# Eight-core delta-rule and local-attention kernel: zero-tile multiplies, 64x64 doubling products, merged gate projections

## The chip, the cores and the metric

The program runs on the 8 cores of one Trainium2 chip, on two dies of four cores. Each core computes a quarter of one of two sequences. The cores exchange nothing. The metric is device time in microseconds of the slowest core; the profile is of the slowest core too, but the trace holds all eight.

## The reference

Everything is float32; the input is 2 sequences of 2048 tokens and 256 channels. The first half is a layer of delta-rule attention with 4 heads of 64 channels, mixed with a moving average:

```python
q, k, v = (short_conv(x @ W, conv) for W, conv in ...)      # kernel size 4, then silu
beta, gamma, mix = sigmoid(x @ Wb), sigmoid(x @ Wdec), sigmoid(short_conv(x @ Wmix) + bias)
attn = where(strict_lower, -(k_beta @ k.T), 0)              # chunks of 32 tokens
attn = inverse of (I - attn) by forward substitution        # unit lower triangular
u, w = attn @ v, attn @ k_beta
for each chunk:                                             # state S: 64 x 64 a head
    u_adj = u - w @ S
    o = q @ S + tril(q @ k.T) @ u_adj
    S = S + k.T @ u_adj
ema[t] = gamma[t] * ema[t-1] + (1 - gamma[t]) * v[t]        # gamma: one value a head
o = rms_norm((1 - mix) * o + mix * ema); x = layernorm(x + o @ Wo)
```

Then come two layers, each of local attention (8 heads, windows of 128 tokens, rotary positions) and a gated feed-forward part with exact gelu, and a last layer norm.

## The kernel before, in words

A core works through 8 *pairs* of 128-token windows, w = 0 to 7, for the delta-rule state. Pairs 0 to 3 only carry the state forward; from pair 4 (`FULL_FROM`) on the queries and the mix gate are computed too, and from window 9 on there are outputs. These feed the two later layers, of which the core computes its own 4 windows and the few before them.

Each pair goes through five stages, written as Python generators, and each letter of an engine's order string takes one piece of one stage: P projections, A convolutions and moving average (`averages`), M products of keys and queries (`products`), D doublings, E recurrence and output (`end`); f, a, m, o are front, attention, feed-forward and closing norm of the later layers. The strings ORDER_PE, ORDER_DVE, ORDER_ACT and ORDER_POOL are fixed tables, one per engine, and set the order of all its work. Between engines there are semaphores alone.

*Projections.* Products go into a ring of two PSUM banks (`proj`, tiles a_projected): k, v, g, q, b. L479 multiplies transposed tokens (xT) by weights. For the decay gate g the four columns of Wdec are first copied to 256 columns (wdecw), so that the product comes out already spread over channels; ScalarE takes its tanh (L948) and VectorE makes gam from it (L744). For beta (L513) the tokens are the stationary operand and 4 columns stream; for the mix gate (L510, pairs 4 to 7) the 4 columns are stationary.

*Doublings.* A pair's inverse (L602 marks its end: the products X12 that join two halves of 64 tokens) is made by block doubling in 5 levels. The buffers S0, R and Sx hold for 8 head-and-window blocks m the diagonal blocks of the inverse so far, half of the columns in `firsts`, half in `seconds`. In each level TensorE transposes the firsts (L581) and multiplies masked lower blocks by the seconds (L585, 32x32 results); ScalarE copies both results to SBUF (L1045: 512 columns to TG, L1047: 256 columns to G1); TensorE forms the second product (L593, 128x64 stationary, 128 columns); VectorE subtracts it from the seconds (L851) into the next buffer, in the next level's column order, while GpSimd copies the firsts (L1156). L833 (VectorE) masks the lower blocks for the next level.

*Recurrence.* L616, L626, L634, L643, L647, L654 and L673 are its products, L525 and L562 the transposes and products of M.

*Tokens and weights* come by DMA at the start; xT in 8 parts, one a pair.

## Time and profile before

| what | value |
|---|---|
| median of 3 runs | 537.13 us (536.58 to 586.98) |
| profiled execution, its time | 537.14 us |
| its span, core 1, the slowest | 535.2 us |
| spans of the 8 cores | 527.9 to 535.2 us |
| mean granted TensorE clock of the cores | 0.964 to 0.980 |
| busy: TensorE, VectorE, ScalarE, GpSimd | 474.4, 370.3, 312.0, 245.4 us |

The time of an execution is a little longer than the slowest core's span. Busy time of TensorE counts a multiply from its start to the end of its pipeline, so several short ones overlap. The granted clock of 1.00 is 2.4 GHz, 0.50 is 1.2 GHz. The trace of the other cores is read with the same views as that of core 1. The recorded run of 586.98 us is far from the other two.

### The profile page before, as it was taken

How to read it: one execution, taken by the hardware profiler on the slowest of the kernel's cores; microseconds unless marked ns; L12 is line 12 of the kernel's file. 1: busy time of each engine (PE TensorE's matmuls, PEld its weight loads, DVE VectorE, ACT ScalarE, POOL GpSimd, SP SyncE). 2: the span in 40 equal slices, each digit the busy share in tenths (PEclk: the TensorE clock that was granted, in tenths of full speed). 3: DMA queues.
4: the chain of work that ended last, by engine and by line, in shares of the span. 5: the costliest groups of instructions: out<-in, count | busy, mean ns of one | idle time of the engine just before them, and what ended most of it. 6: DMA issues, size and time to landing. Idle time of an engine off the chain costs nothing.

```text
span 535.2 us, 14989 instructions; the slowest of 8 cores (527.9 to 535.2 us)
## 1 busy us (share of the span) xinstructions
PE 474.4 (89%) x5611; PEld 351.4 (66%) x5611; DVE 370.3 (69%) x1037; ACT 312.0 (58%) x810; POOL 245.4 (46%) x337
## 2 busy tenths in 40 slices
PE   7898999989988867888888898999999999999964
PEld 6776676766766655654565576776777766867853
DVE  2758668796897689655678657777678687594532
ACT  1776877869896394534553356656556555655401
POOL 1227444464553346657659342463455353454121
PEclk9889999999998599999999899999999999999888
DMA  7773000000000002100000800000000000000000
GB/s 154 165 191 114 29 2 2 2 2 2 2 3 1 4 1 67 41 9 2 2 2 1 322 2 1 2 1 1 3 2 0 4 1 2 1 10 4 11 10 10
DMA packets 18266, 15.87 MB, mean 30 GB/s; under 512 B 9150, under 2 KB 17044, under 8 KB 18196
## 3 DMA queue, kind: packets, MB, share of 16 engines
q1 hardware_dynamic: 17108, 14.65, 9.8%
q8 instruction: 45, 0.74, 0.6%
q10 hardware_dynamic: 1088, 0.27, 0.3%
q14 instruction: 25, 0.20, 0.1%
HBM read 14.40 MB, written 0.52 MB: 28 GB/s over the span
## 4 chain that ended last, share of the span: by engine, by line
PE 33%; issue 12%; POOL 8%; DVE 5%; ACT 2%; POOLq 0%; DVEq 0%; ACTq 0%
PE a_projected L1530 8%; PE a_Q L1654 4%; PE a_Q L1666 4%; PE a_Z L1654 3%; POOL f_rc L2029 2%; PE a_turned L1564 2%; PE a_Q L1618 2%; PE a_turned L1576 2%; PE a_Q L1591 2%; POOL f_qk L2035 1%; PE a_Q L1603 1%; PE a_projected L1541 1%; PE a_Z L1657 1%; POOL a_rn L1131 1%; POOL a_ro L1166 1%
## 5 line engine op out<-in xcount | busy, mean ns | idle before, releaser
L1940 ACT ACTIVATE f_E<-f_masked,f_nmax 128x192 f32<-128x192 f32 (+1 forms) x88 | 38.9, 444 | 15.8 <-DVE f_nmax L1751 15.6
L479 PE MATMUL a_projected<-a_xT,a_wA 128*128 128x256 f32 x160 | 44.4, 419 | 2.3 <-DMA a_wA<-in_Wk_dram 2.2
L1530 PE MATMUL a_projected<-r_wqkv,f_xT 128*128 128x512 f32 x80 | 40.4, 632 | 2.5 <-ACT f_xT L1896 2.5
L2024 POOL TENSOR_TENSOR f_rn<-f_rf,r_nhalf 128x8 f32<-128x8 f32 x24 | 40.2, 1673 | 2.0
L2029 POOL TENSOR_TENSOR f_rc<-f_rc,f_rs 128x512 f32<-128x512 f32 x24 | 30.4, 1268 | 14.2 <-DVE f_rs L1737 13.9
L479 PEld LDWEIGHTS a_projected<-a_xT,a_wA 128*128 128x128 f32 x160 | 30.9, 206 | 8.2 <-DMA a_xT<-in_xT_dram 2.4
L1751 DVE CUSTOM_DVE_ANT_0 f_masked<-r_mask,a_turned 128x192 f32<-128x192 f32 (+1 forms) x88 | 27.1, 349 | 13.0 <-PE a_turned L1564 12.8
L1045 ACT ACTIVATE a_TG<-a_Q 128x512 f32<-128x512 f32 x40 | 24.0, 600 | 18.0 <-PE a_Q L585 17.4
L1904 ACT ACTIVATE f_sq<-a_projected 128x512 f32<-128x512 f32 (+1 forms) x24 | 14.3, 597 | 32.8 <-PE a_projected L1530 27.0
L1530 PE MATMUL a_projected<-f_wqkv,f_xT 128*128 128x512 f32 (+1 forms) x68 | 32.3, 597 | 0.1
L593 PE MATMUL a_Q<-a_TG 128*64 128x128 f32 x160 | 26.7, 292 | 6.2 <-ACT a_G L1047 5.5
L1764 DVE TENSOR_SCALAR f_E<-f_E,f_rsum 128x192 f32<-128x192 f32 (+1 forms) x88 | 29.6, 378 | 1.6
L2022 POOL TENSOR_SCALAR f_rf<-f_ss 128x8 f32<-128x8 f32 x24 | 6.1, 256 | 51.5 <-DVE f_ss L1713 51.3
L593 PE MATMUL a_Q<-a_G,a_TG 128*64 128x128 f32 x160 | 27.2, 295 | 0.0
L1770 DVE COPY f_ET<-a_turned 128x384 f32<-128x384 f32 (+1 forms) x44 | 22.5, 511 | 6.5 <-PE a_turned L1576 6.2
L1823 DVE SCALAR_TENSOR_TENSOR f_uT<-a_Z,r_bias,f_gel 128x128 f32<-128x128 f32 (+1 forms) x50 | 14.4, 338 | 18.0 <-PE a_Z L1654 9.4
L593 PEld LDWEIGHTS a_Q<-a_TG 128*64 128x64 f32 x160 | 17.4, 142 | 13.9 <-ACT a_TG L1045 9.4
L2041 POOL TENSOR_SCALAR f_ve<-f_mv 128x1 f32<-128x1 f32 x10 | 2.3, 229 | 51.9 <-DVE f_mv L1797 51.8
L2035 POOL TENSOR_TENSOR f_qk<-f_rc,f_rn 128x512 f32<-128x512 f32 x24 | 25.6, 1066 | 0.9
L1960 ACT ACTIVATE f_gel<-a_Q,r_bias 128x128 f32<-128x128 f32 (+1 forms) x50 | 14.8, 363 | 16.8 <-PE a_Q L1654 16.7
L1530 PEld LDWEIGHTS a_projected<-r_wqkv,f_xT 128*128 128x128 f32 x80 | 14.2, 196 | 14.8 <-issue 10.9
L1576 PE MATMUL a_turned<-r_ident,f_E 128*128 128x128 f32 (+1 forms) x132 | 21.4, 270 | 1.6 <-DVE f_E L1764 1.4
(230 smaller groups left out, 1426.0 us busy)
## 6 DMA issues: line engine op xcount, KB each, us to landing
a_xT<-in_xT_dram SPq DMA_DIRECT2D x8, 256.0 KB, 9.0
r_wqkv<-in_wqkv_dram SPq DMA_DIRECT2D x1, 1536.0 KB, 9.7
f_wqkv<-in_wqkv_dram SPq DMA_DIRECT2D x1, 1536.0 KB
r_w<-in_w_dram SPq DMA_DIRECT2D x1, 1364.0 KB
f_w<-in_w_dram SPq DMA_DIRECT2D x1, 1364.0 KB
r_X<-in_x_dram SPq DMA_DIRECT2D x1, 896.0 KB, 9.4
r_rope<-in_rope_dram SPq DMA_DIRECT2D x1, 896.0 KB, 11.7
r_w<-in_w_dram SPq DMA_DIRECT2D x1, 640.0 KB
```

Source lines behind the costliest of these rows:

```text
L479: mm = pe.matmul(proj.bank(w, x)[:, f * T2:(f + 1) * T2], tile[:, k, :], xT[:, k, tokens], start=(k == 0), stop=(k == 1))
L593: mm = pe.matmul(second[half(e), of_pair(b)], TG[:, b * P + e * HP:b * P + (e + 1) * HP], G[:, of_pair(b)], start=True, stop=True)
L1045: act.activation(TG[:], Q[0][:], ACT.Copy).then_inc(*TG_ready.by(w, i))
L1530: mm = pe.matmul(bank[rows_in_front(l, w), :], xT[:, k, given_columns(l, w, w * W + 1 - k)], wqkv[l][:, k, part * INNER:(part + 1) * INNER ...
L1576: mm = pe.transpose(T[:, columns(l, w, i * W)], shares[own, i * W:(i + 1) * W], ident[own, own])
L1654: mm = pe.matmul(bank[:, columns(l, w, i * W)], w1[l][:, k, cols], zT[:, k, rows(l, w)], start=(k == 0), stop=(k == 1))
L1751: low = dve.tensor_tensor_reduce(masked[g % 2][own, j, :], mask[own, kind, j, :], S[j][own, (g % 2) * BAND:(g % 2 + 1) * BAND], 1.0, 3e38, ...
L1764: share = dve.tensor_scalar(E[g % 2][own, j, :], E[g % 2][own, j, :], rsum[own, h:h + 1], None, ALU.mult)
L1940: e = act.activation(E[g % 2][own, j, :], masked[g % 2][own, j, :], ACT.Exp, scale=-1.0, bias=nmax[own, h:h + 1], accum_out=psum_e[own, h: ...
L2024: pool.tensor_tensor(rn[:, part, :], rf[:, part, :], nhalf[:, 0:FH], ALU.pow).then_inc(*rn_ready.by(l, w, part))
L2029: pool.tensor_tensor(rc[:, part, :], rc[:, part, :], rs[:, part, :], ALU.add).then_inc(*rot_summed.by(l, w, part))
L2035: pool.tensor_tensor(qk[:, part, :].rearrange("p (h d) -> p h d", h=FH), rc[:, part, :].rearrange("p (h d) -> p h d", h=FH), along(rn[:, p ...
```

## The change

Four things are changed.

1. *Zero-tile multiplies.* ORDER_PE has two new letters, x and y (47 and 40 of them). Each takes the next bank of a ring (x: the ring of M's transposes, then F0 of the later layers; y: H1 of the later layers), waits until its last readers are done, and issues two 128x128 multiplies of a tile of zeros into it. Before the ring's first use a letter issues nothing.
2. *Doubling products.* The columns of firsts and seconds alternate instead of lying in two halves (`side_of`), and the next level's order is a rotation of a block's columns (`rotated`). The first products are laid more densely, so that TG has 384 columns and G1 has 128, and the second product is made of 64x64 tiles with 64 columns, into two PSUM banks; the subtraction is one instruction for each bank.
3. *Gate projections.* Wmix, Wdec and Wb lie in one stationary tile wH, at column offsets 32, 64 and 96; one product h gives all three. ScalarE takes tanh of its decay and beta rows into bd; TensorE transposes bd for beta, and multiplies it with `spread`, a 0/1 matrix, which copies each decay row to the 64 channels of its head (use s). VectorE reads beta and gam from PSUM. The order of ring uses is k, v, h, s, q.
4. The transposes of s2 (raw) no longer wait for s1 and ema; the order tables of all engines are new.

```diff
-        p_uses = [(w, x) for w in range(PAIRS) for x in (("k", "v", "g", "q", "b") if full(w) else ("k", "v", "g", "b"))]
+        p_uses = [(w, x) for w in range(PAIRS) for x in (("k", "v", "h", "s", "q") if full(w) else ("k", "v", "h", "s"))]
...
         ORDER_PE = (
-            "PPPPPPPPPPPMPPPMMMPPMPPPPPMMPMEMPMPPPDMDMPDPMDMPDPMDMDMPDMDMPPDEDPDEMPEDPMDEMPEMDEDEMPPEPEMDMDPDMDPE"
+            "xxyyyxPxxxyxxMyyxxxxPyPxxPyPxyPxxxPPxPPyxPxPxyMyPMPPMMMPPMMPPMPPPMPDMDMEMDPDMPDMPDMDPMDPDMDMPDEMDEP"
...
+        def side_of(tile, d):
+            return tile[:].rearrange("p (m d) -> p d m", d=2)[:, d]
...
+        def rotated(tile, d):
+            return tile[:].rearrange("p (m d c) -> p m d c", d=2, c=QP)[:, :, d]
...
-                yield from project(w, "g", [wdecw[:, :, f * P:(f + 1) * P] for f in range(2)])
+                    pe.wait_ge(heads_placed, 1)
+                yield from project(w, "h", [wH[:]])
+                yield
+                if w == 0:
+                    pe.wait_ge(spread_ready, 1)
+                pe.wait_ge(*bd_ready(w))
+                pe.wait_ge(*prem_ready(w))
+                for b in range(2):
+                    mm = pe.transpose(proj.bank(w, "h")[:, T2 + b * P:T2 + (b + 1) * P], bd[g][:, of_pair(b)], ident[:])
+                mm.then_inc(*beta_turned.by(w))
+                for read in proj.last_read(w, "s"):
+                    pe.wait_ge(*read)
+                for f in range(2):
+                    mm = pe.matmul(proj.bank(w, "s")[:, f * T2:(f + 1) * T2], spread[:, f, :], bd[g][:], start=True, stop=True)
+                mm.then_inc(*proj.full.by(w, "s"))
...
-                    for b in range(2):
-                        for e, G in enumerate((TG[:, 2 * P:4 * P], G1[:])):
-                            mm = pe.matmul(second[half(e), of_pair(b)], TG[:, b * P + e * HP:b * P + (e + 1) * HP],
-                                           G[:, of_pair(b)], start=True, stop=True)
+                    for c in range(2):
+                        for r in range(2):
+                            for e, G in enumerate((TG[:, 2 * P:3 * P], G1[:])):
+                                mm = pe.matmul(second_of[r][half(e), c * HP:(c + 1) * HP], TG[half(r), c * P + e * HP:c * P + (e + 1) * HP],
+                                               G[half(r), c * HP:(c + 1) * HP], start=True, stop=True)
...
+            def idle_in(rings):
+
+                while True:
+                    ring = next((ring for ring in rings if ring.full.signalled < len(ring.uses)), rings[-1])
+                    i = ring.full.signalled
+                    if i > 0:
+                        for read in ring.free_for(i):
+                            pe.wait_ge(*read)
+                        for _ in range(2):
+                            pe.matmul(ring.banks[i % len(ring.banks)][:, 0:P], warm[:], warm[:], start=True, stop=True)
+                    yield
...
-                dve.tensor_scalar(gam[:], gth[g][:], 0.5, 0.5, ALU.mult, ALU.add).then_inc(*gam_ready.by(w))
+                dve.tensor_scalar(gam[g][:].rearrange("p f k -> p (f k)"), proj.bank(w, "s")[:], 0.5, 0.5, ALU.mult, ALU.add)\
+                    .then_inc(*gam_ready.by(w))
...
-                    dve.tensor_tensor(next_order(buffer(g, i + 1), i, 1), as_next(seconds(buffer(g, i)), i),
-                                      as_next(second, i), ALU.subtract).then_inc(*R_ready.by(w, i))
+                    for r in range(2):
+                        made = dve.tensor_tensor(rows_of_pairs(rotated(buffer(g, i + 1), 1), r),
+                                                 rows_of_pairs(by_head(side_of(buffer(g, i), 1)), r),
+                                                 second_of[r].rearrange("p (c j x) -> p c j x", c=2, j=2), ALU.subtract)
+                    made.then_inc(*R_ready.by(w, i))
...
-                    act.activation(TG[:], Q[0][:], ACT.Copy).then_inc(*TG_ready.by(w, i))
+                    act.activation(TG[:], Q[0][:, 0:3 * P], ACT.Copy).then_inc(*TG_ready.by(w, i))
```

Three places of TensorE's row. First the start, pairs 0 and 1, before:

```order
L479 MATMUL a_projected1<-a_xT,a_wA 128x256 [waits a_wv]
L479 MATMUL a_projected1<-a_xT,a_wA 128x256 x3
L479 MATMUL a_projected0<-a_xT,a_wdecw 128x256 [waits a_pre,a_decay_folded]
L479 MATMUL a_projected0<-a_xT,a_wdecw 128x256 x3
L513 MATMUL a_projected1<-a_wbeta,a_xT 128x4 [waits a_heads,a_pre]
L513 MATMUL a_projected1<-a_wbeta,a_xT 128x4 x3
L479 MATMUL a_projected0<-a_xT,a_wA 128x256 [waits a_gth,a_xT_loaded1]
L479 MATMUL a_projected0<-a_xT,a_wA 128x256 x3
L479 MATMUL a_projected1<-a_xT,a_wA 128x256 [waits a_bth]
```

and now (wH is the merged gate tile, bd its tanh):

```order
L483 MATMUL a_projected0<-a_xT,a_wH 128x256 [waits a_pre,a_heads_placed]
L483 MATMUL a_projected0<-a_xT,a_wH 128x256
L506 MATMUL a_projected0<-r_ident,a_bd0 128x128 [waits a_prem,a_bd]
L506 MATMUL a_projected0<-r_ident,a_bd0 128x128
L511 MATMUL a_projected1<-a_bd0,a_spread 128x256 [waits a_pre]
L511 MATMUL a_projected1<-a_bd0,a_spread 128x256
L483 MATMUL a_projected0<-a_xT,a_wA 128x256 [waits a_beta,a_xT_loaded1]
L483 MATMUL a_projected0<-a_xT,a_wA 128x256 x3
L483 MATMUL a_projected1<-a_xT,a_wA 128x256 [waits a_gam]
```

The gates' products are fewer, two transposes and the 0/1 product stand in their place, and the keys and values of pair 1 wait for VectorE's beta and gam where they waited for ScalarE's two tanh before.

Second the last level of pair 5, before (Q and turned are PSUM tiles):

```order
L663 MATMUL a_Z<-r_ident,a_o31 128x128 [waits a_o3T,a_om,a_o3]
L663 MATMUL a_Z<-r_ident,a_o31 128x128
L673 MATMUL a_Z<-a_woA,a_o3T1 128x256 [waits a_xs,a_folded,a_o3T]
L673 MATMUL a_Z<-a_woA,a_o3T1 128x256
L581 MATMUL a_Q0<-r_ident,a_Sx 128x128 [waits a_L,a_C,a_R]
L581 MATMUL a_Q0<-r_ident,a_Sx 128x128
L585 MATMUL a_Q0<-a_Sx,a_KK1 32x32
```

and, behind 15 more rows of L585 and transposes and products of the next pair (L525, L562), its second product, before:

```order
L593 MATMUL a_Q1<-a_TG 64x128 [waits a_G1,a_TG]
L593 MATMUL a_Q1<-a_G1,a_TG 64x128
L593 MATMUL a_Q1<-a_TG 64x128
L593 MATMUL a_Q1<-a_G1,a_TG 64x128
L616 MATMUL a_Z<-a_St,a_tT10 128x128 [waits a_om,a_xs,a_S,a_kq_turned]
```

and now:

```order
L668 MATMUL a_Z<-r_ident,a_o31 128x128
L691 MATMUL a_turned1<-r_zeros 128x128 [waits a_em,a_vb]
L691 MATMUL a_turned1<-r_zeros 128x128
L691 MATMUL a_turned1<-r_zeros 128x128 [waits a_em,a_vb]
L691 MATMUL a_turned1<-r_zeros 128x128
L678 MATMUL a_Z<-a_woA,a_o3T1 128x256 [waits a_xs,a_folded,a_o3T]
L678 MATMUL a_Z<-a_woA,a_o3T1 128x256
L598 MATMUL a_Q0<-a_TG 64x64 [waits a_G1,a_TG]
L598 MATMUL a_Q0<-a_G1,a_TG 64x64
L598 MATMUL a_Q1<-a_TG 64x64
L598 MATMUL a_Q1<-a_G1,a_TG 64x64
```

The output product L678, which stood ahead of the level's first products (L581, L585), now stands behind them with two pieces of zero multiplies ahead of it, and the second product has eight multiplies of 64 columns (four are shown) in two banks where it had four of 128 in one.

Third the end of the row, now; before it ended with the L1666 group, here L1690:

```order
L1690 MATMUL a_Q1<-f_w2_1,f_uT 128x256 [waits f_u_ready]
L1690 MATMUL a_Q1<-f_w2_1,f_uT 128x256
L691 MATMUL a_projected0<-r_zeros 128x128 [waits f_qT]
L691 MATMUL a_projected0<-r_zeros 128x128
L691 MATMUL a_projected0<-r_zeros 128x128 [waits f_qT]
L691 MATMUL a_projected0<-r_zeros 128x128
L691 MATMUL a_Z<-r_zeros 128x128 [waits f_u_ready]
```

Behind the last real multiply stand 12 pieces, of which the first ones are shown.

## Rows read from the trace of the kernel before

**Rows 1.** The page of core 1: busy times; granted clock in 40 slices.
```profile
PE 474.4 (89%) x5611; PEld 351.4 (66%) x5611; DVE 370.3 (69%) x1037; ACT 312.0 (58%) x810; POOL 245.4 (46%) x337
...
PEclk9889999999998599999999899999999999999888
```

**Rows 2.** Windows, core 0: us; busy PE, PEld, DVE, ACT, POOL; clock, DMA.
```profile
57.95:161.63 103.68, 94.61 (x1591) 70.32 (x1588) 85.53 (x180) 84.00 (x218) 51.47 (x76) 1.00 0.01 3
161.63:189.55 27.92, 21.11 (x383) 16.05 (x383) 21.89 (x52) 18.48 (x49) 12.77 (x18) 0.88 0.01 2
...
252.83:527.90 275.07, 250.32 (x2308) 184.19 (x2304) 183.53 (x626) 138.99 (x371) 117.76 (x140) 0.97 0.06 19
```

**Rows 3.** The same view of cores 1, 2, 3 (two rows) and 5.
```profile
166.64:196.97 30.33, 24.60 (x382) 19.02 (x383) 21.96 (x52) 18.38 (x49) 12.36 (x18) 0.72 0.01 2
...
160.84:191.87 31.03, 24.45 (x382) 18.96 (x383) 21.88 (x52) 18.48 (x49) 12.76 (x18) 0.72 0.01 2
...
167.19:196.30 29.11, 22.13 (x382) 16.96 (x383) 21.88 (x52) 18.47 (x49) 12.77 (x18) 0.83 0.01 2
...
259.58:532.90 273.32, 248.47 (x2308) 183.51 (x2304) 183.57 (x626) 139.06 (x371) 117.73 (x140) 0.98 0.06 19
...
255.29:528.10 272.81, 247.74 (x2308) 182.41 (x2304) 183.55 (x626) 139.12 (x371) 117.72 (x140) 0.98 0.06 19
```

**Rows 4.** Timeline of core 1's last 18 us.
```profile
517.73 3.59 PE L1654 MATMUL a_Q<-f_zT,f_w 128*128 128x128 f32 x16 [0.82 <-DVE f_zT L1813]
...
521.15 1.95 PE L1654 MATMUL a_Z<-f_zT,f_w 128*128 128x128 f32 x16
...
526.09 3.02 PE L1666 MATMUL a_Q<-f_w,f_uT 128*128 128x256 f32 x12 [0.55 <-ACT f_gel L1964]
...
533.05 0.33 SPq L2097 DMA_DIRECT2D out_dram<-f_y  x1
```

**Rows 5.** Groups by form, core 1: count, busy us, mean ns, idle before.
```profile
L479 PE MATMUL a_projected<-a_xT,a_wA 128*128 128x256 f32 x160 | 44.4, 419 | 2.3 <-DMA a_wA<-in_Wk_dram 2.2
...
L479 PE MATMUL a_projected<-a_xT,a_wdecw 128*128 128x256 f32 x64 | 17.7, 412 | 2.4 <-ACT a_pre L934 2.4
...
L1045 ACT ACTIVATE a_TG<-a_Q 128x512 f32<-128x512 f32 x40 | 24.0, 600 | 18.0 <-PE a_Q L585 17.4
...
L525 PE MATMUL a_turned<-r_ident,a_s 128*128 128x128 f32 x78 | 16.4, 319 | 3.4 <-DVE a_s L779 2.9 <-DVE a_qk L813 0.4
L1723 DVE TENSOR_TENSOR f_rc<-a_projected,f_tab 128x512 f32<-128x512 f32 x23 | 15.7, 681 | 0.1
...
L1047 ACT ACTIVATE a_G<-a_Q 128x256 f32<-128x256 f32 x40 | 15.5, 386 | 0.0
...
L866 DVE TENSOR_TENSOR a_St<-a_St,a_Z 64x128 f32<-64x128 f32 x32 | 9.1, 284 | 7.5 <-PE a_Z L654 7.2
L513 PE MATMUL a_projected<-a_wbeta,a_xT 128*128 128x4 f32 x64 | 9.0, 264 | 0.5 <-ACT a_pre L934 0.5
...
L851 DVE TENSOR_TENSOR a_Sx<-a_R,a_Q 128x256 f32<-128x256 f32 x16 | 6.7, 418 | 10.5 <-PE a_Q L593 10.4
...
L510 PE MATMUL a_projected<-a_xT,a_wmix 128*4 128x256 f32 x16 | 4.1, 379 | 0.0
...
L744 DVE TENSOR_SCALAR a_gam<-a_gth 128x512 f32<-128x512 f32 x8 | 3.3, 412 | 0.0
```

**Rows 6.** TensorE's timeline and chain, core 1: start, duration, what.
```profile
16.36 3.69 PE L479 MATMUL a_projected<-a_xT,a_wA 128*128 128x256 f32 x16
...
158.31 0.44 PE L581 MATMUL a_Q<-r_ident,a_R 128*128 128x128 f32 x2
158.68 0.35 PE L585 MATMUL a_Q<-a_R,a_L 64*32 64x32 f32 x32
...
166.64 0.68 PE L602 MATMUL a_Q<-a_R,a_KK 64*64 64x64 f32 x16 [1.10 <-DVE a_R L851]
...
243.64 0.67 PE a_Q L593 x8
```

237 lines of the change are left out of this document (113 added, 124 removed).

## The prediction

> **What bounds the kernel now.** I read the page's busy times first, then the same stretch of the program on several cores, then single levels of the doubling, then the last ten microseconds.
>
> The page of core 1 (span 535.2 us, time 537.14 us, so 1.9 us lie around the span) has TensorE busy 89% of the span, the others 46 to 69%, and a granted clock that is at 9 tenths nearly everywhere and at 5 tenths in one slice [rows 1]. The reader is to see that TensorE leads, and that somewhere its clock is halved (1.2 instead of 2.4 GHz).
>
> Next I cut the run where the inverse of a pair is finished (L602, once per pair). The program then shows itself as nearly deterministic. From the end of pair 0 to that of pair 4 core 0 takes 103.68 us, and every other core the same within 0.05. TensorE is busy 94.6 us of it (91%), VectorE 85.5, ScalarE 84.0 [rows 2]: TensorE first, the others close. From pair 4 to pair 5 the cores differ, and they differ as their clocks do: 27.92 us at a mean clock of 0.88, 29.11 at 0.83, 30.33 and 31.03 at 0.72 [rows 2, 3]. TensorE is busy only 21 to 25 us of these, so this stretch is bound by the chain between engines, and a half clock stretches the chain's TensorE part. Core 0's 27.92 us hold 3.35 us of missing clock (0.12 of 27.92), core 2's 31.03 hold 8.7; so 5.3 us of missing clock cost 3.1 us, 0.58 us each. At full clock the stretch would take 27.92 - 0.58 x 3.35 = 26.0, from core 3's row 29.11 - 0.58 x 4.95 = 26.2; I use 26.1.
>
> The last part, from pair 7 to the end, is the feed-forward and local-attention part and takes 275.07 us on core 0, 273.32 on core 3, 272.81 on core 5 [rows 2, 3]. The three differ in how many of two short half-clock stretches they had: two, one, none. These cost 2.26 us together. A third, before the end, is on all cores: a group of 16 multiplies takes 3.59 us where the next group of 16 takes 1.95 [rows 4], 1.6 us more; with what follows it, 1.7.
>
> **The change, part by part**, each term against core 1's 535.2 us.
>
> *Zero-tile multiplies.* Of the 87 new letters 36 issue something (the others come before their ring's first use): 12 pieces after pair 4's inverse and before pair 6's, two further on, 22 in the last part, 12 of these behind the last real multiply. If they hold the clock everywhere, core 1 gains 4.2 us between pairs 4 and 5 and 4.0 in the last part; but core 3, at 532.9 us, gains only 3.0 and 2.2, and then is the slowest, at 527.7. So the slowest core falls by 7.5 us at most. I take three quarters, -5.6: a filler waits for a bank to be free and cannot stand everywhere, and the start of the program, where half clock also appears, has none that acts. Bounds 0 and -7.5.
> Their own price: a piece is four 128-column instructions, at 1.95/16 us each 0.49 us [rows 4]; 12 pieces are 5.9 us, in a stretch in which TensorE is idle 6.8 us of 27.9. I take +0.7, bounds 0 and +5.9. The waits in front of them are for readers of a bank (em, vb, mixs); behind each is queued the next product of the doubling, for which ScalarE and VectorE wait, so a reader that is late costs there. The 12 pieces at the end are 5.9 us from 529.1; the last store is issued until 533.4 and the program ends at 535.2 [rows 4], so they just fit; at half clock they would end at 541 (+5.7).
>
> *Gate projections.* TensorE loses the wide decay product (17.7 us in 64 instructions), the beta product (9.0) and the mix product (4.1), 30.8 us [rows 5]. It gains, per pair, 4 instructions of the merged product and 4 of the 0/1 product at 44.4/160 = 0.28 us, and 2 transposes at 16.4/78 = 0.21: 8 x (8 x 0.28 + 0.42) = 21.1 us [rows 5]. Net -9.7 us, of which 7.5 fall between pairs 0 and 4, since the mix product was only in pairs 4 to 7 and all projections are done by then. There TensorE is 91% busy and VectorE 82%, so I let two thirds through: -5.0, bounds -9.7 and 0.
> VectorE's gam now reads PSUM: 0.41 us becomes about 0.68 (L1723, same width, from PSUM) [rows 5], 8 x 0.27 = 2.2 us, mostly beside other work: +0.5, bounds 0 and +2.2.
> New waits: TensorE waits for ScalarE's tanh before it can transpose, and the next pair's key projection stands behind it, with ScalarE waiting for that; the bank of the value projection is now held until VectorE's gam. In the middle other letters lie between. At the start nothing does: pair 1's projections run now from 16.4 to 20.0 us [rows 6], and the value half would wait until VectorE has done the taps of pair 0. I take +1.0, bounds -1 and +3.
>
> *The doubling level.* The two ScalarE copies shrink from 512 and 256 columns to 384 and 128. They take 600 and 386 ns, so 0.84 ns a column, and each loses 0.107 us: -0.214 a level [rows 5]. VectorE's subtraction is split in two; it takes 0.42 us now, and the nearest row for half of it is the 64x128 addition at 0.284 [rows 5], so +0.15 a level. The second product goes from 8 instructions of 128 columns to 16 of 64 columns on 64x64 tiles. The trace has this form already: 16 instructions of L602 take 0.68 us, and the 8 of L593 take 0.67 [rows 6]. So 0. Sum -0.06 a level, 40 levels: -2.4 if the level's chain were all; since four of five intervals are shared with TensorE's load, -1.5, bounds -8.6 (only ScalarE counts) and +6.0 (only VectorE counts).
> One rule speaks for more here: the Trainium skill, TensorEngine Tiling (Array Packing), Theoretical Speedup, gives up to 4x where both small dimensions are at most 64, against 2x for one. By it the product would halve to 0.34 us; it is a rival below.
> Operands of the transposes and of the first product are now read at every second element, by TensorE and by GpSimd, and the masking products of VectorE are written with gaps. No row of this trace has such a read on TensorE; VectorE's subtraction, which writes runs of 2 elements at the first level and of 32 at the last, takes 0.42 us at all of them [rows 5]. Bound from below 0; from above a doubling of the 0.44 and 0.35 us of these two steps [rows 6]. I take 0, because each element is still 4 bytes in the same order. The Trainium skill, SBUF — State Buffer, Door 1, says that two hits in a 16-byte line suffice for full rate; a step of two fp32 elements gives just that, and no row here shows it.
> The raw transposes no longer wait for s1 and ema: a wait fewer, taken into the -1.5.
>
> **Sum**: -5.6 + 0.7 - 5.0 + 0.5 + 1.0 - 1.5 = -9.9. Span 525.3, with 1.9 around it **527.2 us**. The profiled time, 537.14, is the median of before (537.13), so nothing is to be converted. That is 1.8% less; 2% (10.7 us) is about what a measurement of this kernel tells from no change.
>
> **Rivals.**
> 1. *The clock is not held* (the change doesn't do what it says): new idle places open where no filler stands, since TensorE now has less real work. For: the start has drops of its own, the new order moves every gap. Against: fillers stand where three drops are. Time: 527.2 + 5.6 = 532.8.
> 2. *Stage one is bound by the chain, not by TensorE's load*: the removed multiplies become waits for VectorE, which gets 6 + 2.2 us more. For: VectorE at 82% and the level's unchanged sum. Against: TensorE at 91%. Terms -5.0 and -1.5 gone: 533.7.
> 3. *All goes through*: -7.5, -7.5 for the projections between pairs 0 and 4, -4 for the levels, +1.5 for the rest: -17.5, 519.6.
> 4. *Four tiles at once*: the product halves, 40 x 0.34 = 13.6 us less on TensorE and on the chain, two thirds of it through: 518. Against it is L602's 0.68. The page is the one named above.
> 5. *Strided operands are slow on TensorE* (the other side): each level's transposes and first products, 0.44 and 0.35 us with overlap 0.7 together, take twice as long. At 91% load nothing hides it: 40 x 0.7 = 28 us, 555. It decides from 0.52 us a level (20.6 us over 40), where the time passes 547.9.
>
> **How the numbers follow.** Forecast 0.33; rival 1 0.20; rival 2 0.22; rival 3 0.14; rival 4 0.05; rival 5 0.06. The range goes from 518.0, with rivals 3 and 4 in it, to 538.0, just over rivals 1 and 2 at 0.8 of both (527.2 + 0.8 x 12.1 = 536.9) and 1 us of a worse start; outside are rival 5 and the far ends, under 0.2. Faster by over 2% means below 526.4: rivals 3 and 4 and 0.4 of the forecast, with little of the others, 0.34. Slower by over 2%: 0.06. Within 2%: 0.60.
>
> **What the changed profile would show.** Clock: the stretch between the inverses of pairs 4 and 5 at 26 to 27 us and clock 1.00 on all cores, and the last group of 16 multiplies at 1.95 us. Projections: pair 0 to pair 4 in about 98 us. Level: copies at 0.49 and 0.28 us, the two subtractions together at 0.57, the product in the same 0.67. Rival 5 would show as longer weight loads on the transposes. The prediction is wrong if the pairs' intervals don't shrink while all the busy times do, or if fillers are seen holding the product behind them.

## The result and the profile after

The changed kernel takes 517.94 us (median of 4 runs, 511.65 to 523.19) against 537.84 us for the kernel before in the same session: the ratio is **0.960, interval 0.948 to 0.971**. In some runs the cores of one die run several per cent longer at a lower granted clock, or one core is very late; such runs are in the medians of times but not in ratios, core medians and the single times named below. A second session of the same kernel gave 0.960 (0.956 to 0.963). The prediction was 527.2 us with a range of 518.0 to 538.0; the time lies just under its low end, and faster by about 20 us where 10 were forecast.

The reported time is that of the slowest core, and single cores are late by chance. So beside it this text uses the **core median**: the median of all cores' spans in the runs of a kernel. Before it is 531.0 us (96 cores; 530.8 in another session, 531.9 in a third), after it is 507.2 and 507.9 (24 cores each). By this measure the change brings 23.5 us; 3 to 4 of them are lost again to late cores, as is told below. It isn't exact either: a kernel that differs from the changed one by less than 0.2 us in its intervals (the one with another order of the 16 multiplies, below) has 505.2. Differences of some 2 us in core medians say nothing by themselves.

The page of the changed kernel is that of its slowest core, core 0, a late one. Busy times, and the granted clock in 40 slices:

```profile
span 521.2 us, 15845 instructions; the slowest of 8 cores (504.6 to 521.2 us)
...
PE 463.6 (89%) x6011; PEld 351.3 (67%) x6011; DVE 375.0 (72%) x1082; ACT 307.2 (59%) x806; POOL 247.0 (47%) x337
...
PEclk9996699999999997999999999999999999999999
```

The clock of [rows 1] stood at 5 tenths in one slice and was low in others; here it is at 9 nearly everywhere, with two slices at 6 in this core's late start. The share of TensorE is still 89%, but its 463.6 us now hold 21 us of zero-tile multiplies.

Next come the same stretches as in [rows 2, 3], cut at the inverse of each pair (L602 before, L607 after), for core 5, once of the kernel before and once of the changed one. Columns: stretch, length, busy time of PE, PEld, DVE, ACT, POOL, mean clock, DMA. The stretches are pair 0 to 4, 4 to 5, 5 to 6, 6 to 7, and pair 7 to the end:

```profile
59.20:162.88 103.68, 94.65 (x1592) 70.32 (x1588) 85.54 (x180) 84.11 (x218) 51.53 (x76) 1.00 0.01 2
...
192.00:219.16 27.16, 21.15 (x409) 15.97 (x408) 22.90 (x57) 15.74 (x42) 15.62 (x23) 1.00 0.16 54
219.16:255.29 36.13, 29.75 (x461) 19.77 (x462) 18.98 (x47) 14.92 (x36) 23.58 (x32) 1.00 0.02 5
```

```profile
59.64:152.13 92.49, 83.65 (x1712) 65.29 (x1711) 83.11 (x196) 78.52 (x215) 48.99 (x73) 1.00 0.01 3
152.13:176.79 24.66, 21.53 (x455) 17.89 (x456) 23.26 (x57) 16.71 (x48) 15.71 (x21) 1.00 0.01 3
176.79:204.84 28.05, 23.68 (x511) 19.35 (x505) 24.15 (x62) 15.92 (x44) 17.88 (x26) 1.00 0.16 52
204.84:236.98 32.14, 28.25 (x481) 19.43 (x476) 20.58 (x51) 13.65 (x35) 22.84 (x32) 1.00 0.04 5
236.98:507.40 270.42, 256.44 (x2400) 191.16 (x2396) 181.33 (x626) 144.78 (x375) 118.43 (x139) 0.99 0.06 19
```

Pair 0 to 4 went from 103.68 to 92.49 us on core 5, and every other core shows the same within 0.1: 11.2 us less, where the forecast had "about 98". The clock was full there in both, so the zero tiles have no part in it. TensorE's share fell only from 91 to 90%, VectorE's rose from 83 to 90%. Pair 4 to 5 takes 24.7 (26 to 27 was expected), on two cores 25.8 and 26.0 at clock 0.93. Pair 6 to 7 takes 32.1 instead of 36.1. Pair 5 to 6 takes 0.9 more, and on two of the eight cores (0 and 7) 30.0 and 30.3 at clock 0.89, in a stretch in which the kernel before kept its clock on all cores. The last part is 270.4 against 272.8 on this core and 275.1 on most.

Now the forms, core 5 of the changed kernel, which answer to [rows 5]. Columns: count, busy us, mean ns of one, idle time before it:

```profile
L598 PE MATMUL a_Q<-a_TG 64*64 64x64 f32 x320 | 18.4, 228 | 6.6 <-ACT a_G L1072 6.1
L598 PE MATMUL a_Q<-a_G,a_TG 64*64 64x64 f32 x320 | 18.3, 230 | 0.0
...
L1070 ACT ACTIVATE a_TG<-a_Q 128x384 f32<-128x384 f32 x40 | 19.6, 490 | 20.4 <-PE a_Q L589 20.0
L1072 ACT ACTIVATE a_G<-a_Q 128x128 f32<-128x128 f32 x40 | 11.0, 274 | 0.0
L879 DVE TENSOR_TENSOR a_Sx<-a_R,a_Q 128x128 f32<-128x128 f32 x32 | 7.7, 281 | 3.3 <-PE a_Q L598 3.1
...
L733 DVE TENSOR_SCALAR a_gam<-a_projected 128x512 f32<-128x512 f32 x8 | 5.5, 682 | 0.0
L511 PE MATMUL a_projected<-a_bd,a_spread 128*128 128x256 f32 x32 | 9.1, 412 | 0.0
L483 PE MATMUL a_projected<-a_xT,a_wH 128*128 128x256 f32 x32 | 8.8, 398 | 0.8 <-ACT a_pre L964 0.8
L506 PE MATMUL a_projected<-r_ident,a_bd 128*128 128x128 f32 x16 | 3.6, 312 | 1.8 <-ACT a_bd L979 0.8 <-issue 0.5 <-ACT a_prem L987 0.4
...
L584 PEld LDWEIGHTS a_Q<-r_ident,a_Sx 128*128 128x128 f32 x32 | 5.4, 201 | 2.8 <-DVE a_Sx L879 1.9 <-issue 0.4
```

The second product is eight multiplies of the program; each shows as two rows of the trace, so 16 a level. Copies at 490 and 274 ns, subtractions at 0.28 each, gam at 0.68, the three new projection steps at 21.5 us in sum: these are the forecast's numbers within a few per cent. The second product isn't. The line of L593 in the kernel before held TensorE 52 us over 40 levels (26.3 and 25.8); the two lines of L598 hold it 36.7. From the start of its first to the end of its last multiply the product takes 0.46 or 0.47 us in 37 of 40 levels, where L593 took 0.65 or 0.66 in most. The last row is the strided weight load: 201 ns. The same load of the kernel before, read without a step, and its L593:

```profile
L593 PE MATMUL a_Q<-a_G,a_TG 128*64 128x128 f32 x160 | 26.3, 288 | 0.0
L593 PE MATMUL a_Q<-a_TG 128*64 128x128 f32 x160 | 25.8, 285 | 6.0 <-ACT a_G L1047 5.4
...
L581 PEld LDWEIGHTS a_Q<-r_ident,a_Sx 128*128 128x128 f32 x32 | 3.5, 141 | 3.7 <-DVE a_Sx L851 2.5 <-issue 0.5
```

TensorE's last microseconds on core 5, which answer to [rows 4] (start, length, what): the last real product, the fillers behind it, and the last store:

```profile
498.35 3.02 PE L1690 MATMUL a_Q<-f_w,f_uT 128*128 128x256 f32 x12 [0.55 <-ACT f_gel L1988]
501.30 1.16 PE L691 MATMUL a_projected<-r_zeros 128*128 128x128 f32 x8
...
504.98 0.61 PE L691 MATMUL a_Z<-r_zeros 128*128 128x128 f32 x4
505.30 0.33 SPq L2121 DMA_DIRECT2D out_dram<-f_y  x1
```

The fillers end 0.3 us after the last store is issued and 1.8 us before the end: they fit.

### The profile page after: what moved, and what is told of

Its sections match the earlier page's. It is cut to its first block, busy times and chain, and to the rows that moved or that the text cites. A ratio compares the mean times of both kernels' runs of the same rounds, so it can differ in the third digit from the quotient of the medians.

```text
span 521.2 us, 15845 instructions; the slowest of 8 cores (504.6 to 521.2 us)
## 1 busy us (share of the span) xinstructions
PE 463.6 (89%) x6011; PEld 351.3 (67%) x6011; DVE 375.0 (72%) x1082; ACT 307.2 (59%) x806; POOL 247.0 (47%) x337
## 4 chain that ended last, share of the span: by engine, by line
PE 45%; issue 20%; DVE 14%; ACT 11%; POOL 8%; DVEq 0%; POOLq 0%; ACTq 0%
PE a_projected L1554 8%; PE a_Z L1678 4%; PE a_Q L1678 4%; PE a_Q L1690 3%; ACT a_th L1000 2%; PE a_turned L1588 2%; PE a_turned L1600 2%; PE a_Q L1642 2%; PE a_Q L1615 2%; PE a_turned L527 1%; POOL f_qk L2059 1%; PE a_Q L1627 1%; PE a_projected L1565 1%; PE a_projected L483 1%; PE a_Q L598 1%
## 5 line engine op out<-in xcount | busy, mean ns | idle before, releaser
L1964 ACT ACTIVATE f_E<-f_masked,f_nmax 128x192 f32<-128x192 f32 (+1 forms) x88 | 39.0, 445 | 17.3 <-DVE f_nmax L1775 14.2
L483 PE MATMUL a_projected<-a_xT,a_wA 128*128 128x256 f32 x160 | 43.1, 404 | 2.5 <-DVE a_gam L733 1.3
L1554 PE MATMUL a_projected<-r_wqkv,f_xT 128*128 128x512 f32 x80 | 38.9, 609 | 1.6 <-ACT f_xT L1920 1.6
L1775 DVE CUSTOM_DVE_ANT_0 f_masked<-r_mask,a_turned 128x192 f32<-128x192 f32 (+1 forms) x88 | 26.9, 348 | 11.5 <-PE a_turned L1588 11.2
L483 PEld LDWEIGHTS a_projected<-a_xT,a_wA 128*128 128x128 f32 x160 | 29.4, 198 | 7.9 <-DVE a_gam L733 1.7
L1554 PE MATMUL a_projected<-f_wqkv,f_xT 128*128 128x512 f32 (+1 forms) x68 | 32.1, 594 | 0.7 <-ACT f_xT L1920 0.7
L1070 ACT ACTIVATE a_TG<-a_Q 128x384 f32<-128x384 f32 x40 | 19.6, 489 | 20.9 <-PE a_Q L589 20.6
L527 PE MATMUL a_turned<-r_ident,a_s 128*128 128x128 f32 x78 | 15.3, 301 | 16.5 <-issue 13.7
L1788 DVE TENSOR_SCALAR f_E<-f_E,f_rsum 128x192 f32<-128x192 f32 (+1 forms) x88 | 28.0, 360 | 1.6
L1181 POOL COPY a_R<-a_Sx 128x256 f32<-128x256 f32 x16 | 9.9, 619 | 36.3 <-DVE a_Sx L879 36.2
L2059 POOL TENSOR_TENSOR f_qk<-f_rc,f_rn 128x512 f32<-128x512 f32 x24 | 25.3, 1056 | 1.0
L598 PE MATMUL a_Q<-a_TG 64*64 64x64 f32 x320 | 18.6, 230 | 6.2 <-ACT a_G L1072 5.8
L598 PEld LDWEIGHTS a_Q<-a_TG 64*64 64x64 f32 x320 | 13.7, 135 | 14.2 <-ACT a_TG L1070 9.4
```

The source lines that it names most:

```text
L483: mm = pe.matmul(proj.bank(w, x)[:, f * T2:(f + 1) * T2], tile[:, k, :], xT[:, k, tokens], start=(k == 0), stop=(k == 1))
L598: mm = pe.matmul(second_of[r][half(e), c * HP:(c + 1) * HP], TG[half(r), c * P + e * HP:c * P + (e + 1) * HP], G[half(r), c * HP:(c + 1) * ...
L1554: mm = pe.matmul(bank[rows_in_front(l, w), :], xT[:, k, given_columns(l, w, w * W + 1 - k)], wqkv[l][:, k, part * INNER:(part + 1) * INNER ...
L1775: low = dve.tensor_tensor_reduce(masked[g % 2][own, j, :], mask[own, kind, j, :], S[j][own, (g % 2) * BAND:(g % 2 + 1) * BAND], 1.0, 3e38, ...
L1788: share = dve.tensor_scalar(E[g % 2][own, j, :], E[g % 2][own, j, :], rsum[own, h:h + 1], None, ALU.mult)
L1964: e = act.activation(E[g % 2][own, j, :], masked[g % 2][own, j, :], ACT.Exp, scale=-1.0, bias=nmax[own, h:h + 1], accum_out=psum_e[own, h: ...
```

## The experiments

All lengths between pairs' inverses are read as in the two fences of windows above, from a core at full clock unless a clock is given. At full clock they repeat from core to core within 0.1 us, in few places within 0.3. The table is in us; the sections below say what follows:

| kernel | 0 to 4 | 4 to 5 | 5 to 6 | 6 to 7 | 7 to end | core median |
|---|---|---|---|---|---|---|
| before | 103.7 | 26.1 (at full clock, as estimated ahead) | 27.2 | 36.1 | 272.8 to 275.1 | 531.0 |
| changed | 92.5 | 24.7 | 28.05 | 32.1 | 268.8 to 270.4 | 507.5 |
| changed, old level | 97.1 | 26.5 | 29.05 | 32.6 | 268.8 to 270.5 | 517.3 |
| changed, product on one row half | 94.9 to 95.1 | 25.3 | 28.6 | 32.35 | 268.8 to 270.5 | 509.9 |
| changed, wide copies | 94.5 | 25.5 | 28.35 | 32.4 | 268.8 to 270.2 | 510.3 |
| changed, load put back | 97.9 | 24.7 | 28.05 | 32.0 | 268.8 to 270.4 | 514.3 |
| before, new level | 100.0 | 30.0 (clock 0.72) | 27.5 (at full clock) to 30.6 | 35.3 | 273.0 to 275.3 | 529.5 |

### The level, put in and taken out

**New level in the kernel before.** The edit is the level's part of the diff alone: the tile layouts, L598's product, the two copies and the two subtractions, and GpSimd's copy.

```
-                    for b in range(2):
-                        for e, G in enumerate((TG[:, 2 * P:4 * P], G1[:])):
-                            mm = pe.matmul(second[half(e), of_pair(b)], ...
+                    for c in range(2):
+                        for r in range(2):
+                            for e, G in enumerate((TG[:, 2 * P:3 * P], G1[:])):
+                                mm = pe.matmul(second_of[r][half(e), ...
```

> The kernel before with the doubling level's new layout alone (rotated columns, smaller copies, second product in 16 multiplies on 64x64 tiles into two banks); the old order, gate projections and waits. Theory one, the level's chain sets the pace: the product takes 0.46 instead of 0.67 us and the copies 0.21 less, against 0.14 more for the subtraction and 0.05 for the weight loads, so 0.25 to 0.3 us a level; from pair 0 to pair 4 (20 levels) 97 to 99 us instead of 103.7, and 526 to 530 us in all. Theory two, TensorE's load sets it and the layout pays only once the gate projections are gone: 101.5 us or more from pair 0 to 4, and 533 us or more in all.

Measured: 537.5 us, ratio 1.003 (1.000 to 1.006): no gain. Core 1:

```profile
60.86:160.86 100.00, 91.94 (x1752) 69.94 (x1748) 85.02 (x201) 80.10 (x218) 50.17 (x76) 1.00 0.01 3
160.86:190.90 30.04, 23.80 (x423) 18.65 (x423) 23.00 (x58) 17.98 (x50) 13.02 (x18) 0.72 0.01 2
190.90:220.73 29.83, 24.50 (x448) 18.37 (x449) 22.78 (x62) 14.34 (x41) 15.19 (x23) 0.83 0.14 49
```

It gains 3.7 us from pair 0 to 4, between the two theories' cases (4.7 or more, and 2.2 or less), and loses it behind: in pair 5 to 6 the clock, which was 1.00 before, falls to 0.83, and on some cores also once in the first stretch (25.5 us instead of 24.05 from pair 0 to 1). That the shorter steps make the clock fall is argued from its coming with them; no run shows which idle time does it, and ahead of the fall in the first stretch TensorE has no idle time of over 0.5 us.

**Old level in the changed kernel.**

```
-                    act.activation(TG[:], Q[0][:, 0:3 * P], ACT.Copy)
+                    act.activation(TG[:], Q[0][:], ACT.Copy)
...
```

and the level's other lines likewise; order, projections and fillers as changed.

> The changed kernel with the old doubling level (8 multiplies of 128 columns, copies of 512 and 256 columns, one subtraction); order, gate projections, fillers and waits as changed. Theory one, the level's chain sets the pace: from pair 0 to pair 4 it goes back from 92.7 to 98 or 99 us, and the whole to 526 to 530 us. Theory two, the removed load is what paid: 92.7 to 95 us and 518 to 521 us.

Measured: 522.8 and 523.6 us, ratio 0.976 (0.971 to 0.982). Core 5:

```profile
60.91:158.00 97.09, 87.35 (x1551) 65.46 (x1551) 82.53 (x176) 82.70 (x215) 50.15 (x74) 1.00 0.01 3
158.00:184.49 26.49, 22.34 (x415) 18.05 (x416) 23.42 (x52) 17.57 (x48) 15.83 (x21) 1.00 0.01 2
```

So in the new order the level is worth 4.6 us from pair 0 to 4, and 1.8, 1.0 and 0.5 behind: 7.9 us in all, and 10 by the core median, in which the clock's chances have a part. What the rest of the change brings from pair 0 to 4 is the other half and more, 103.7 to 97.1.

### What in the level pays

**The product's four quarters.** L598's multiplies read upper and lower rows in turn and write upper and lower columns. This kernel lets all 16 read the upper rows:

```
-  mm = pe.matmul(second_of[r][...], TG[half(r), ...], G[half(r), ...])
+  mm = pe.matmul(second_of[r][...], TG[half(0), ...], G[half(0), ...])
```

> The changed kernel with the 16 multiplies of the second product all reading the upper 64 rows (both halves of the sum from the same half of the operands, so the inverse is another matrix; nothing else changes). If the product is short because both row halves of the array work at once: it goes from 0.46 to 0.68 us, as the 16 multiplies of L607 take, which all read the lower rows; 0.22 us a level, 4 us from pair 0 to pair 4 and 8 us in all, about what the old level cost. If only the size of one multiply counts: 0.46 us and no change.

Measured: 0.68 or 0.69 us in 37 of 40 levels. First and last of one product's 16 starts in this kernel, core 5, then of the changed kernel, core 0 (start, length):

```profile
75.41 0.27 PE L598 MATMUL a_Q<-a_TG 64*64 64x64 f32 x1
...
75.87 0.22 PE L598 MATMUL a_Q<-a_G,a_TG 64*64 64x64 f32 x1
```

```profile
41.70 0.27 PE L598 MATMUL a_Q<-a_TG 64*64 64x64 f32 x1
...
41.94 0.22 PE L598 MATMUL a_Q<-a_G,a_TG 64*64 64x64 f32 x1
```

The same 16 multiplies start within 0.46 us on one row half and within 0.24 on both. And the whole, core 1:

```profile
55.50:150.40 94.90, 87.50 (x1712) 69.46 (x1711) 83.58 (x196) 79.05 (x214) 49.25 (x74) 1.00 0.01 3
```

2.4 us more from pair 0 to 4 and 1.4 behind, 3.8 in all. These stretches hold the 35 levels of pairs 1 to 7, so of 35 x 0.22 = 7.7 us that the product is shorter, half come through.

**The order of the 16.** With r as the outer loop the first eight multiplies use the upper rows, the last eight the lower ones.

> The changed kernel with the 16 multiplies of the second product issued row half by row half, so that neighbours in the queue share the upper or the lower half of the array and only two of its four quarters are in use at a time. If the four quarters are why the product takes 0.46 us: it takes 0.6 to 0.7 us, the chain of a level grows by 0.15 to 0.2 us, pair 0 to pair 4 takes 95.5 to 96.5 us, the whole 522 to 526. If it is the number of columns of one multiply that counts: 0.46 us as before, and 518 us.

Measured: 0.48 us instead of 0.46, 92.6 us from pair 0 to 4, ratio 0.965 (0.959 to 0.971), core median 505.2. Neither theory: the product does run on both row halves, since the one-half kernel is slower, but the order of issue doesn't matter. What counts is how many of the 16 fall on each quarter (4 here, 8 in the one-half kernel), not which are neighbours.

**The copies.** TG and G1 at their old sizes, the copies 512 and 256 columns wide.

> The changed kernel with ScalarE's two copies of a level at their old widths, 512 and 256 columns instead of 384 and 128 (the added columns are read by nobody). The old level in the new order cost 4.5 us more from pair 0 to pair 4; the product, put back alone, accounts for 2.4 of it. If the copies are the rest: 0.21 us a level and 2 to 3 us from pair 0 to 4 (94.6 to 95.6), 3.5 to 5 us in all. If the copies are hidden and the rest lies in the layout's other parts: under 1 us.

Measured: 523.5 us (522.0 to 526.5), ratio 0.976 (0.968 to 0.983), far more than the 3.5 to 5 us of the expectation; but in all four runs the slowest core was 8 to 12 us above the median one, and the core median is 510.3. Copies of 596 and 382 ns, and on core 1:

```profile
L1070 ACT ACTIVATE a_TG<-a_Q 128x512 f32<-128x512 f32 x40 | 23.8, 596 | 19.9 <-PE a_Q L589 19.5
...
59.47:153.97 94.50, 84.02 (x1711) 65.38 (x1710) 83.03 (x196) 82.16 (x215) 49.00 (x73) 1.00 0.01 3
```

2.0 us more from pair 0 to 4, 1.4 behind, 3.4 in all of 35 x 0.21 = 7.5. Product and copies together make 7.2 of the level's 7.9 us. The remaining 0.7 may be what the two share; the subtraction, the strided reads and GpSimd's copy were not tried alone.

### Load on TensorE, or the order

**Load put back.** The two 0/1 multiplies are issued three times over, which changes no value.

```
-                for f in range(2):
+                for f in (0, 1, 0, 1, 0, 1):
                     mm = pe.matmul(proj.bank(w, "s")[:, f * T2:(f + 1) * T2], spread[:, f, :], ...
```

> The changed kernel with the 0/1 products issued three times each, 4 more multiplies of 256 columns per pair: 1.1 us a pair and 8.8 us in all come back on TensorE, close to the 9.7 us that the merged projections take from it; the values stay the same. If TensorE's load sets the pace between pairs 0 and 4, two thirds of the 4.5 us there come through: 92.7 becomes 95.7 us, and the whole 3 to 5 us more. If the chain between engines sets it: 93 us and no more than 1 us in all.

Measured: 519.9 us, ratio 0.968 (0.964 to 0.973), core median 514.3. Core 0:

```profile
59.68:157.61 97.93, 90.38 (x1743) 71.39 (x1743) 83.16 (x196) 78.60 (x215) 49.92 (x73) 1.00 0.01 3
```

TensorE is busy 6.7 us more from pair 0 to 4, and the stretch takes 5.4 us more. The load is larger than the expectation says: the 0/1 product goes from 32 to 96 rows, 8 more a pair and not 4, and from 8.2 to 22.0 us busy. So it didn't come through whole, as the next expectation has it, but by four fifths. By this alone one would say that TensorE's load sets the pace and of the projections' 7.5 us some six came through.

**Load taken out of the kernel before**, with the old level and with the new one; each sum's second half is left out.

```
-  yield from project(w, "g", [wdecw[...] for f in range(2)])
+  yield from project(w, "g", [wdecw[...] for f in range(2)], parts=1)
...
-                    for k in range(2):
+                    for k in range(1):
```

> The kernel before with half of the wide decay product and half of the beta product left out (one of two sums each; decay and beta are other numbers), 6 of TensorE's multiplies and 1.7 us less per pair; old order, old level. The load put back in the changed kernel came through whole (8.8 us, 5.4 of it from pair 0 to 4). If load also sets the pace in the old order: pair 0 to 4 in 96 to 98 us instead of 103.7. If the old order binds the steps in another way: 101 us or more.

> The same light load with the new doubling level and the relaxed waits of the raw transposes, in the old order. In the new order the level brought 4.5 us from pair 0 to 4 and 7.8 us in all seven intervals, in the old order at full load 3.7 and about 3. If it was the load that kept the level's gain down: 4.5 us less than with the old level from pair 0 to 4, 92 to 93 us, and the intervals behind pair 4 shrink too. If it is the order: 3.7 us less or smaller, and no gain between pairs 5 and 6.

Core 2 of the old level's kernel, then core 2 of the new level's:

```profile
60.73:164.84 104.11, 91.33 (x1561) 67.14 (x1558) 85.39 (x180) 83.43 (x218) 51.65 (x76) 0.98 0.01 2
```

```profile
59.79:158.58 98.79, 87.53 (x1722) 65.55 (x1717) 85.06 (x201) 79.42 (x218) 50.31 (x76) 1.00 0.01 3
```

With the old level nothing is gained: 104.1 us, 106.2 on the cores that lost the clock twice. Put together from the intervals that some core ran at full clock (25.3, 22.1, 24.3, 31.2) it would be 102.9 with 90.1 us busy, so 0.8 us for 31 multiplies less and 4.6 us less busy time (the row's 91.33 has multiplies at half clock in it). With the new level it is 98.8 where full load gives 100.0: 1.2 us for 4.4 us less busy time (91.94 to 87.53). So in the old order a fifth to a quarter of load taken off comes through, and in the new order four fifths of load put on. The two aren't the same test: load was taken off at one place in one order and put on at another in the other, and load put on can count where load taken off doesn't. That the order makes the difference is likely, not shown; no run took load off the changed kernel or put it on the kernel before. The theory that load kept the level's gain down falls too: the gain is 4.1 at light load, the same as 3.7 at full.

**The raw transposes' waits**, put back in the changed kernel:

```
                 pe.wait_ge(*s2_ready(w))
+                pe.wait_ge(*s1_ready(w, "v"))
+                pe.wait_ge(*ema_ready(w, 1))
```

> The changed kernel with the waits for s1 and ema ahead of the raw transposes put back. If they are covered, as the forecast took: 92.5 us from pair 0 to 4 and the same intervals behind. If the transposes stood behind VectorE's average: up to 0.5 us a pair more, 94.5 us from pair 0 to 4.

Measured in one run: 22.17, 22.76, 21.70 us for the first three intervals, as without them, and 28.05 and 32.1 later. They are covered.

What stays open: of the 6.6 us between the kernel before and the changed one with the old level, how much is the order and how much the merged projections, which also take 3 us of VectorE's and 1.4 us of ScalarE's busy time away in this stretch (85.54 to 82.53, 84.11 to 82.70). The light-load kernels say that 4.5 us less load is worth some 1 us without the new order. The new projections in the old order were not tried, as the pieces of the two don't fall on the same places.

### The zero tiles

**None at all** in the changed kernel:

> The changed kernel without its zero-tile multiplies; everything else as changed. If they hold the clock: the half-clock stretches between pairs 4 and 5, at two places of the last part and behind the last real multiply come back, and with them 4 to 7 us, so 522 to 525 us against 518. If the new order itself closed the gaps in which the clock fell: no more than 1.5 us, 518 to 519.5, with a clock as before in the trace. In either case the stretch between the inverses of pairs 0 and 4, at full clock before and after, stays at 92.7 us.

Measured: 519.2 and 521.2 us, core median 511.9 against 507.5: 4.4 us. Core 3:

```profile
55.48:148.26 92.78, 83.79 (x1712) 65.32 (x1711) 83.39 (x196) 78.81 (x216) 49.58 (x74) 1.00 0.01 3
148.26:173.07 24.81, 19.66 (x424) 15.28 (x424) 23.31 (x57) 16.70 (x48) 15.80 (x21) 0.93 0.01 3
173.07:202.78 29.71, 25.31 (x494) 20.03 (x488) 24.14 (x62) 15.92 (x44) 17.83 (x26) 0.83 0.14 49
...
234.62:507.10 272.48, 248.31 (x2308) 183.35 (x2304) 181.42 (x626) 144.80 (x375) 118.59 (x139) 0.97 0.06 19
```

Between pairs 4 and 5, where all cores of the kernel before lost the clock, three of eight keep it here without any zero tile (24.5 us), as the new order and the rest closed part of the gaps. On the mean of the eight cores the stretches take, with the pieces and without, 25.0 and 25.9 us from pair 4 to 5, 28.6 and 30.1 from 5 to 6, 32.1 and 31.9 from 6 to 7, and 270.1 and 272.4 behind pair 7.

**Only the late ones:**

> The changed kernel with only those zero-tile multiplies that stand behind the start of the last fifth of the program's order; the 24 pieces ahead of it removed. If the late ones hold the clock only at the end and the middle ones between pairs 5 and 7: pair 5 to 6 goes from 28.05 to 30 us, a half-clock stretch comes back between the inverses of pairs 4 and 6, and the part after pair 7 stays at 269 to 270.5; the median core 2 us slower. If the middle ones cost as much as they hold: no change.

Measured: 514.7, 515.0 and 512.3 us, core median 508.4; 29.5 to 32.7 us from pair 5 to 6, 31.8 from pair 6 to 7, 268.8 behind pair 7 on nearly all cores. So the late pieces bring over 3 us (272.4 to 269.0 on the mean), and the middle ones, which hold the clock between pairs 4 and 6, by the core median about 1, which it can't resolve: they gain 2.0 us in pair 5 to 6, cost 0.3 in the next, and with them the clock fell on many cores once near 270 us instead.

**More of them:**

> The changed kernel with six more pieces of zero-tile multiplies: three ahead of the first level of pair 5, where TensorE waits 1 us and the clock fell at 157 us on some cores, and three ahead of the first output product of the last part, where it waits 1.8 us and the clock fell at 270 us on most. If these two waits make the clock fall: no half clock at either place on any core, the part after pair 7 at 268.8 us on all cores instead of 270.4 on most, the median core 1.5 us faster. If the pieces delay what is behind them: 0.5 us lost at each and no gain.

Measured: 24.97 us from pair 4 to 5 and 269.2 behind pair 7, on all cores. At both places the clock is held and the pieces cost 0.3 and 0.4 us. From 4 to 5 that brings nothing on the mean of cores, behind pair 7 it brings 0.9 us; the core median stays at 507.7, where 1.5 us less were expected. The prediction's question whether a piece is free has its answer here: three pieces in a wait of 1 us cost 0.3.

**In the kernel before**, alone and with the new level. The pieces stand behind the same real steps as in the changed kernel.

> The kernel before with nothing but the zero-tile multiplies, behind the same real steps as in the changed kernel. If they hold the clock there too: the stretch between the inverses of pairs 4 and 5 takes 26 to 27 us on all cores, the part after pair 7 271 us, clock 0.99, median core 4 to 6 us faster, 529 to 532 us. If each piece delays what stands behind it by its 0.6 us: 535 us or more.

> The kernel before with the new doubling level, the relaxed waits of the raw transposes, and all the zero-tile multiplies put behind the same real steps as in the changed kernel; old order and old gate projections. The new level alone gained 3.7 us from pair 0 to 4 at full clock and nothing in the end, at a clock of 0.96. If the clock ate it: clock 0.98 to 0.99, 99 to 100 us from pair 0 to 4, 26 to 27 us to pair 5, and a whole of 522 to 527 us. If the level itself brings nothing in the old order: 531 us or more.

Measured: ratios 1.001 (0.997 to 1.006) and 0.999 (0.995 to 1.004). The part behind pair 7 does shrink, to 270.7 us on seven of eight cores. But core 5, pair 4 to 5 and 6 to 7:

```profile
162.84:194.02 31.18, 24.82 (x414) 19.77 (x414) 22.61 (x53) 19.93 (x53) 12.68 (x18) 0.89 0.01 2
...
223.17:260.77 37.60, 30.46 (x464) 20.14 (x465) 18.95 (x47) 14.91 (x36) 24.38 (x34) 1.00 0.03 4
```

31.2 us at clock 0.89, where it was 29.1 at 0.83 without them, and 37.6 instead of 36.1. On four of the eight cores the clock wasn't held at all: 33.5 to 34.7 us at 0.70 to 0.75; with the new level it is 30.6 to 33.1 us at 0.74 to 0.89. One row of that kernel, the weight loads of the pieces:

```profile
L692 PEld LDWEIGHTS a_turned<-r_zeros 128*128 128x128 f32 x48 | 6.0, 190 | 2.6 <-DVE a_qk L834 1.9 <-ACT a_tT L1050 0.2 <-DVE a_vb L828 0.2
```

These pieces wait 2.6 us, 2.1 of them for VectorE, and what is queued behind them waits with them; in the changed kernel the same row has 0.5 at most. Put where another kernel has them, the pieces cost what they hold. Whether a held clock would show the new level's gain in the old order stays open, as the clock wasn't held there.

### Late cores

Core 0 of the changed kernel reached pair 0's inverse at 73.2 us, the others at 57 to 62. What its engines waited for between 40 and 60 us (total, times, longest):

```profile
PEld a_Z L621 <- issue: 14.0, 1, 14.0
PE a_turned L527 <- issue: 13.7, 1, 13.7
```

TensorE stands 14 us in "issue", that is with nothing to wait for that the profile shows. Two other changed kernels show the same wait at the same instruction, 14.2 and 15.1 us, each on one core of eight. Over all profiled cores with the new order and the early loads, 12 of 88 stand there for over 4 us. The same core's windows, the wait in two parts (the last two columns are the DMA engines' busy share and GB/s):

```profile
42.40:52.40 10.00, 0.02 (x1) 0.00 (x0) 2.73 (x8) 0.19 (x1) 2.77 (x6) 0.57 0.17 39
52.40:56.10 3.70, 0.00 (x0) 0.00 (x0) 0.00 (x0) 0.00 (x0) 0.00 (x0) 0.50 0.74 239
```

So the DMA engines are busy only 17% of the first 10 us of the wait, and most bytes of the last part's weights (512 and 640 KB) move at its end; the next expectation, which has these loads on all DMA engines meanwhile, is right for the end alone. The next two kernels move the loads (`load_early_rest`; `after_pair(w)` is `sp.wait_ge(*x12_full(w))`):

```
+    after_pair(0)
     load(t["mask"]...)
+    after_pair(1)
     load(t["wo"]...)
+    after_pair(2)
     load(t["w2"]...)
```

> The changed kernel with the last part's first loads (mask, output weights, second feed-forward weights, 512 and 640 KB) not issued back to back at 30 to 50 us but one each behind the inverses of pairs 0, 1 and 2. On late cores TensorE stands 14 us at the end of a_Z (L621) from 42 us on with nothing that the profile shows to wait for, while these loads move on all DMA engines. If they hold up its instructions: the 14 us wait is gone, the inverse of pair 0 comes at 56 to 62 us on every core, and the slowest core, not the median one, gains: 510 to 512 us. If the wait only moves with the loads: the same spread, and late cores that are late behind pair 0, 1 or 2. If it has nothing to do with them: no change.

and all of them behind `x12_full(3)`:

> The changed kernel with the same loads issued back to back, all behind the inverse of pair 3, at about 126 us. If loads back to back hold up TensorE's instructions wherever they stand: pair 0 in time on every core, and on some cores a wait of several us between pairs 3 and 5; 513 to 518 us. If the place alone mattered, the crowd of loads of the start: 510 to 512 us as with the loads one by one.

Measured: 513.5 us, ratio 0.954 (0.950 to 0.958), and 513.0 us, ratio 0.954 (0.950 to 0.957). On the sixteen profiled cores the longest such wait is 3.7 us in all, and pair 0's inverse comes at 55 to 64 us. Where the loads go now, no wait of this kind opened: their other place, behind pair 3, is as good as one by one. That the early loads have a part is likely; how they do it, with DMA engines mostly idle, isn't shown. Lateness of other kinds stays: in the runs without a trace too, the slowest core lies up to 9.6 us above the median one with the loads moved, and up to 13.5 with the early loads, and the mean of this distance goes only from 6.4 to 5.7 us. The page of the changed kernel shows a DMA queue for instructions beside the one for data:

```profile
q1 hardware_dynamic: 17108, 14.65, 9.4%
q8 instruction: 49, 0.80, 0.7%
```

The Trainium skill, Runtime: NRT & Kernel Launch, Instruction fetch mechanics, says that each engine's sequencer fetches its next instructions over a DMA queue of its own while it runs the present ones. The trace agrees: queue q8 moves 49 packets of 16 KB, and in each of the 25 waits of over 2.5 us that TensorE has between 28 and 90 us, over all cores of all kernels here, it goes on 1.2 to 1.6 us after such a packet landed. On core 0 here the packet starts at 53.9 us, on the other cores at 33 to 42. So the wait is for instructions that come late; what makes the packet late stays open.

**Both edits in one version.** Loads one behind each pair, and two pieces ahead of the last part's first output product.

> The changed kernel with the loads one behind each pair, which took the late starts away (513.5 us against 516 to 519), and with two more pieces of zero-tile multiplies ahead of the first output product of the last part, in TensorE's wait of 1.8 us there. Three pieces there held the clock on all cores and cost 0.4 us (269.2 against 268.8, where without them most cores took 270.4). If two still hold it: 268.8 to 269.0 us behind pair 7 on all cores, the median core 0.5 us faster, 512 to 513.5 us. If they are too few: a mix of 268.8 and 270.4 as before, and 513.5 us.

Measured: 512.7 us, six runs of 509.8 to 515.5, ratio 0.957 (0.954 to 0.961), core median 505.2. Behind pair 7 all eight cores take 268.8 to 269.0. Core 5:

```profile
148.84:173.50 24.66, 21.54 (x456) 17.91 (x457) 23.25 (x57) 16.71 (x49) 15.69 (x21) 1.00 0.01 3
...
233.68:502.50 268.82, 255.96 (x2408) 191.46 (x2404) 181.43 (x626) 144.72 (x375) 118.46 (x139) 1.00 0.06 19
```

Against the changed kernel's 0.960 the intervals overlap, as with the 0.954 of the loads alone; by the core median it is 2.3 us better than the changed kernel, hardly more than that measure scatters, and the loads alone had 505.6. What is shown is that two pieces hold the clock behind pair 7. The changed kernel itself was run again as the measure:

> The changed kernel once more, as the measure for the others on this chip: 512 to 519 us. Its slowest core is one that starts late (the inverse of pair 0 after 65 us instead of 57 to 62), so the median core says more than the slowest: 505 to 508 us.

513.6, 515.3 and 516.6 us, core median 507.9.

## Why the prediction was wrong, point by point

**The step that failed is the doubling level**, -1.5 us in the sum and about -8 on the chip. Two things went wrong in it. The first is the second product, costed at "So 0", because the 16 multiplies of L602 take 0.68 us like the 8 of L593. That was the right form at the wrong place: L602's multiplies all read the lower 64 rows (`KK[g][half(1), ...]`) and so fall on two of the array's four quarters, eight on each; L598's fall on all four. The one-half kernel shows it: the same 16 take 0.68 us there and 0.46 in the changed one. The second is how much of a shorter step comes through. The forecast set the copies' 0.21 us off against the subtraction's 0.15 as if all stood in one row. On the chip the product takes 0.46 us where it took 0.66 (0.68 on one row half), the copies became 0.21 shorter, and of either about half came through; the subtraction, taken for 0.15 longer, can't have cost more than a fraction of that, as the two alone give 7.2 of 7.9 us.

**Rival 4** had this mechanism, with a chance of 0.05, and its time of 518 lies next to the result. But not for its reason alone: it gave the product 0.34 us less and 9 us of the whole, and the product was worth 3.8. Its page, the Trainium skill, TensorEngine Tiling (Array Packing), Theoretical Speedup, has up to 2x for one dimension of 64 or less, from which the forecast made 4x for two. The rows agree on the rate: 16 starts in 0.24 us on four quarters, in 0.46 on two. They differ on the product, whose 0.22 us from the last start to its end doesn't shrink, so that 0.68 becomes 0.46 and not 0.34. **Rival 3**, "all goes through", lies near too with its 519.6, and by luck: it had 4 us for the level, where the runs show 8, and 7.5 for the clock, where they show 4.4.

**Gate projections**, -5.0, +0.5 and +1.0: the merged steps cost the 21.1 us forecast (21.5 measured), gam 0.68. Kernel before to changed kernel with the old level is -6.6 from pair 0 to 4, and 6 to 7 is 3.5 shorter, 5 to 6 1.9 longer, -8.2 in sum; how much of it is the new order's isn't shown. And the reason was wrong: "There TensorE is 91% busy and VectorE 82%, so I let two thirds through." In the kernel before, 4.6 us of busy time taken off TensorE brought 0.8. A busy share of 91% was no proof that load sets the pace; rival 2 was right on that in the old order. On the changed kernel load does count: there, 6.7 us put on cost 5.4. The start, +1.0: no shift, pair 0's inverse came at 57 to 64 us before and at 57 to 62 after on all cores but the late one.

**Clock and fillers**, -5.6 and +0.7: 4.4 us by the core median, of 4.9. The size is right and the places are not. The last group of multiplies is back at full clock, as forecast. But between pairs 4 and 5, where the forecast had 3.0 to 4.2 us, the pieces bring 1.0 on the mean; the stretch fell from 29.1 to 25.0 mostly by the rest of the change. From 5 to 6, where it had nothing, they bring 1.5, and behind pair 7 2.2. And the clock fell at new places, at 157 and 270 us, 1.1 to 1.6 us each, and between pairs 5 and 6 on two cores, 2.0 and 2.2 us. Rival 1's 5.6 us weren't lost, but its reason, new gaps where no piece stands, holds in part.

**Strided operands**, 0: the weight loads of the transposes take 201 instead of 141 ns (206 with the new level in the kernel before), 0.06 us, a tenth of rival 5's price. The Trainium skill, SBUF — State Buffer, Door 1, says that two hits in a 16-byte line suffice for full rate, which a step of two fp32 elements gives; these rows are 60 ns slower, and the measurement decides. VectorE's masking product, written with gaps, went from 523 to 643 ns; TensorE waited for it 0.7 us in all.

**The rest of the distance** is not a step that was sized: pair 6 to 7 fell by 4.0 us, 3.5 of them with the old level too, and this was forecast nowhere. It is new order or projections, which is the question left open.

## What to carry to other kernels

A busy share of 90% doesn't say that an engine's load sets the pace: take some of its work out and look, since here 4.6 us taken off an engine at 91% brought 0.8. Price a small multiply from rows that fall on as many quarters of the array as it will, and not from its shape alone. Shorter steps, a new order and fillers are one edit: the new level brought 3.7 us from pair 0 to 4 in the old order (and the clock took most of it back) and 8 in all in the new one, and fillers placed by another kernel's order brought nothing.

## What the runs showed of the hardware

- 16 multiplies of 64x64 by 64 columns take 0.68 us where all read the same 64 rows, 0.46 where half read the others, and 0.48 with the halves one after the other in the queue: their order hardly matters.
- A weight load of 128x128 fp32 that reads every second fp32 element takes 201 to 208 ns, against 141 to 147 without the step.
- On single cores TensorE stood 14 to 15 us at one instruction, until 1.2 to 1.6 us after a 16 KB packet of the instruction queue landed; 12 of 88 cores stood there over 4 us with weights loaded from 30 us on, and none of 24 with these loads later.
- The granted clock fell to 1.2 GHz on some cores behind waits of TensorE of 1 and 1.8 us, which cost 1.1 to 1.6 us each time; two zero-tile pieces in the longer wait kept it at 2.4 GHz there on all eight cores.
